# A graph transformer kernel: where the 160 scatters of edge counts stand among the phases

**Profiler page.** One profiled execution on the slowest core, in us unless ns is written; L12 is line 12 of the kernel. 1 busy time (PEld: TensorE's weight loads), 2 busy tenths in 40 slices (PEclk: granted clock), 3 DMA queues, 4 the chain that ended last, 5 costly groups with the idle time before them and its releaser, 6 DMA issues. The chain is left out here.

```text
span 2678.4 us, 31969 instructions
## 1 busy us (share of the span) xinstructions
PE 2187.2 (82%) x12453; PEld 1936.1 (72%) x12453; DVE 1113.0 (42%) x1486; ACT 564.6 (21%) x898; POOL 1203.1 (45%) x684
## 2 busy tenths in 40 slices
PE   4999879686883445999589999998598985799997
PEld 4988878586883444999566666663598985689896
DVE  7676757620338854322125555554513104111111
ACT  4221223310201002100024333343201012122221
POOL 2187878432324373544558888877123200111121
PEclk9999989898895675999799999997799975899999
DMA  6655566797730111442147777776522139487963
GB/s 231 243 110 103 100 169 146 93 102 143 141 67 1 32 16 40 137 98 40 1 152 237 233 236 229 238 232 215 214 75 86 64 123 362 139 280 260 319 210 55
DMA packets 251219, 399.91 MB, mean 149 GB/s; under 512 B 145607, under 2 KB 169950, under 8 KB 244706
## 3 DMA queue, kind: packets, MB, share of 16 engines
q1 hardware_dynamic: 78252, 271.62, 28.9%
q0 software_dynamic: 148512, 58.56, 15.1%
q10 hardware_dynamic: 24342, 68.19, 8.8%
HBM read 248.06 MB, written 149.54 MB: 148 GB/s over the span
## 5 line engine op out<-in xcount | busy, mean ns | idle before, releaser
L76 PE MATMUL ps<-rh,wh 128*128 128x418 f32 x1344 | 500.5, 372 | 127.0 <-DVE rl L1358 65.1
L77 PE MATMUL ps<-rl,wh 128*128 128x418 f32 x1344 | 478.5, 356 | 0.0
L78 PE MATMUL ps<-rh,wl 128*128 128x418 f32 x1344 | 477.9, 356 | 0.0
L218 POOL DMA_INDIRECT cnt_flat<-edge_counts x160 | 325.5, 2034 | 280.9 <-DMA cnt_flat<-edge_counts 226.4
L210 POOL DMA_INDIRECT w_flat<-edge_weights x160 | 338.1, 2113 | 195.9 <-DMA w_flat<-edge_weights 106.8
L76 PE MATMUL ps<-wh,rh 128*128 128x256 f32 x1280 | 369.8, 289 | 48.9 <-DVE xres L813 22.7
L76 PEld LDWEIGHTS ps<-rh,wh 128*128 128x128 f32 x1344 | 257.1, 191 | 181.1 <-issue 104.7
L78 PE MATMUL ps<-wh,rl 128*128 128x256 f32 x1280 | 366.5, 286 | 0.0
L77 PE MATMUL ps<-wl,rh 128*128 128x256 f32 x1280 | 366.5, 286 | 0.0
L76 PEld LDWEIGHTS ps<-wh,rh 128*128 128x128 f32 x1280 | 248.0, 194 | 52.0 <-DVE xres L813 24.3
L77 PEld LDWEIGHTS ps<-rl,wh 128*128 128x128 f32 x1344 | 258.5, 192 | 7.1 <-issue 3.6
(11 more groups left out here) (333 smaller groups left out, 3421.1 us busy)
## 6 DMA issues: line engine op xcount, KB each, us to landing
raw<-moe SPq DMA_DIRECT2D x64, 512.0 KB, 5.3
moe_hi<-wh SPq DMA_DIRECT2D x64, 512.0 KB, 2.6
moe_lo<-wl SPq DMA_DIRECT2D x64, 512.0 KB, 4.1
expert_high<-moe_hi SPq DMA_DIRECT2D x16, 1376.0 KB, 14.5
expert_low<-moe_lo SPq DMA_DIRECT2D x16, 1376.0 KB, 18.8
w_flat<-small_rows POOLq DMA_DIRECT2D x4, 4096.0 KB, 26.7
raw<-w_flat POOLq DMA_DIRECT2D x24, 512.0 KB, 5.5
expert_high<-moe_hi SPq DMA_DIRECT2D x8, 1536.0 KB, 24.8
```

What stands on the lines that cost most here:

```text
L76: pe.matmul(out, lh, rh, start=first, stop=False)
L77: pe.matmul(out, lh, rl, start=False, stop=False)
L78: return pe.matmul(out, ll, rh, start=False, stop=last)
L218: pool.indirect_dma_start(out=cnt_flat[:, :], out_offset=bass.IndirectOffsetOnAxis(ap=self.c_index[:, t:t + 1], axis=0), in_=self.count[:, ...
```

**Old kernel.**

- time, median of 3 runs: 2697.95 us (2693.39 to 2704.46)
- the profiled execution's own time: 2680.17 us
- its span: 2678.4 us
- TensorE busy (matmul): 2187.2 us, 82%
- VectorE busy: 1113.0 us, 42%
- GpSimd busy: 1203.1 us, 45%
- scatters of counts: 160, together 325.5 us, mean 2034 ns, idle before them 280.9 us

**Computes.**

```python
xn = layernorm(x)
x = x + L0_gnn(xn, W from scatter-add of edge_weight at (src, dst)) + L0_mix(xn)      # linear attention
x = x + L0_ffn(layernorm(x))                                                         # int8 product
xn = layernorm(x)
def L1_gnn(x, edge_index, W, b):
    row, col = edge_index with self loops
    h = x @ W.T + b
    norm = deg[row] ** -0.5 * deg[col] ** -0.5
    return segment_sum(norm[:, None] * h[col], row, num_segments=n)
x = x + L1_gnn(xn) + L1_mix(xn)                     # attention by random features
x = x + L1_ffn(layernorm(x))                        # eight experts, two for each token
```

**Change tried.** Only the table of shares is changed; the code and the order of the scatters stay. An entry n of a list is the number of scatters issued at the nth place of the phase: in "sparse" beside each item, in "ffn8" once ahead of the products and then behind each of the eight multiplies, in "vh" once behind the four splits, in "fa" behind each of the 72 pieces of expert weights. The totals go from 6, 32, 58 and 64 to 12, 24, 50 and 74.

```diff
-        COUNT_SHARES = {"sparse": [0, 0, 0, 2, 0, 2, 0, 2], "ffn8": [16] + [2] * 8, "vh": [58], "fa": ([1] * 8 + [0]) * 8}
+        COUNT_SHARES = {"sparse": [0, 0, 0, 4, 0, 4, 0, 4], "ffn8": [20, 1, 1, 1, 1, 0, 0, 0, 0], "vh": [50],
+                        "fa": ([1] * 8 + [2]) * 2 + [1] * 54}
```

**Predicted.** TensorE was taken to pace the sparse product and random features, with GpSimd's scatters ending two phases between them. Terms -31.2 - 1.5 - 14 + 12.6 + 0.5 gave about -34 us: 2664 us, range 2651 to 2681.

**Effect.** Change in run time: -1.2%.

The changed kernel takes 2666.56 us (median of 4 runs, 2658.94 to 2671.81) against 2697.57 us before: ratio 0.988, 95% interval 0.9857 to 0.9904, about 31 us faster.

The account below looks back on a forecast made before the run.

Parts of the forecast that it names:

- the rows of the tail: End of the graph rows: with fifty scatters the last issues at 1306.26, not 1337.45, taking 31.2 us off the path.
- The int8 tail: End of the int8 products: without the last two scatters the phase ends near 987.5, against 1001.8: 14 us gained.
- The loss in the sparse product: Sparse product: two more scatters push each pair's DMA chain by about 8.5 us; TensorE stalls 2.8, then 9.8: 12.6 us lost.
- The step that failed: Sparse product: TensorE needs items 4 and 6 at 736.9 and 764.1; their splits, at 731.2 and 759.7, get pushed back.
- The clock at the start of the features: TensorE's restart after the graph rows: a better clock may add an estimated 1.5 us of gain.
- The features: Random features: one or two more scatters per pair of heads fall into GpSimd's waits, costing 0.5 us.
- slower case: Whole kernel: int8 phase keeps its length, sparse product loses 25 us or more, features pay 10: 2704 us; slower given 0.02.

**Why the prediction was right in its sum, and where its terms were off.**

The prediction was 2664 us (2651 to 2681), faster; measured were 2666.56 us.

**The cause of the gain.** Two phases ended with scatters of counts on GpSimd, on which everything else waited. In the graph rows they came one after the other, each about 3.9 us behind the last, while all other engines had finished. With eight fewer there (58 to 50) that phase took 307.1 us in place of 336.9. That move alone, with the eight put into the random features, made the kernel 29 us faster (ratio 0.9898). The forecast counted the rows of the tail (1337.45 - 1306.26 = 31.2 us), and the mechanism was right and the size within 1.4 us.

**The int8 tail** was forecast at 14 us, the time by which the scatters behind the last two multiplies hold up GpSimd's last multiply and the end of the phase. From TensorE's last product to the next phase it shrank from 24.2 to 8.9 us, 15.3 us; taking away only the four scatters behind the last two multiplies shortened the phase by 14.2 us. What the forecast left out is the loop ahead of that tail: from the first column scale to the last it took 72.6 us in place of 77.6. In both traces small operations of VectorE run long while a multiply of GpSimd runs, as here in the kernel before:

```profile
916.19 1.99 POOL L218 DMA_INDIRECT cnt_flat<-edge_counts  x1 [2.44 <-DMA cnt_flat<-edge_counts]
...
917.12 4.01 DVE L1448 TENSOR_SCALAR ffn_scratch<-cst,col 128x128 f32<-128x128 f32 x1
917.41 3.63 POOL L1468 TENSOR_TENSOR tmp<-tmp 128x1254 f32<-128x1254 f32 x1
```

Alone this scale takes 0.29 us; here it ends at 921.13, just after the multiply at 921.04. The five such long rows of lines 1441 and 1448 before add up to 13.5 us over their usual 0.29 us, and the five after to 9.3 us. The six traces fall into two groups. With twelve scatters behind the first six multiplies the loop took 77.6, 78.9 and 79.1 us, and its long rows came to 13.5, 14.2 and 14.4 us over; with four there it took 72.6, 71.6 and 72.6 us, and the long rows came to 9.3, 7.9 and 9.3 us. So that fewer scatters shorten the loop is shown by the runs (in each kernel with four, four more stand ahead of the loop), and that it goes by these long rows is argued from their size. The Trainium skill (SBUF — State Buffer, section "SBUF: two separate sides") states that VectorE's instructions of some kinds (its two-port modes, or two inputs in SBUF beside a GpSimd instruction that reads SBUF) and GpSimd's exclude each other from a port pair that they share: the one that starts first holds it for its whole instruction, and the other waits. That the scale ends with the multiply agrees. The order doesn't show so plainly: the scale's row starts 0.29 us ahead of the multiply's, while a scatter of GpSimd is running, and yet it is the scale that ends last.

**The loss in the sparse product.** TensorE works through eight items of weights here. They come in pairs from chains of accumulating DMAs that GpSimd issues, and the change puts two more scatters ahead of the second chain and two more ahead of the third. The loss was forecast at 12.6 us, as idle time of TensorE of 2.8 us ahead of item 4 and 9.8 us ahead of item 6. Measured: 18.8 us longer. The idle times were 6.1 and 7.2 us, 13.3 in all, so that this sum was near, but not its steps. The step that failed is what TensorE waits for. The forecast took the split of the item that it needs; it waited for the eviction that empties its banks, which VectorE's program has only behind the split of the next item. Item 4 was split by 755.6, the eviction ended at 760.07, and TensorE restarted at 760.12. Item 6 was split by 792.3, the eviction ended at 796.40, and TensorE restarted at 796.50. The row of this second eviction in the kernel before:

```profile
762.34 1.52 DVE L1284 SCALAR_TENSOR_TENSOR xres<-ps,bcol,xres 128x1254 f32<-128x1254 f32 x1
```

It ended at 763.86, and TensorE began item 6 at 764.02: there were 0.2 us to spare, and not the 4.4 us between the item's split (759.7) and the time at which it was needed (764.1). Counted from the first completing DMA, the extra scatters pushed the chain of DMAs by 8.1 us for one pair and 8.2 us more for the next (8.5 each were forecast), and this eviction and the start of item 6 came 16.6 us later. The second thing left out is the clock: behind the second stall TensorE ran at half clock first, which cost about 2.3 us. Together these are 18.9 us, against the 18.8 us measured. What TensorE lost earlier, to the slower clock at its start (0.72 of full speed in one stretch of 4 us) and behind the first stall, adds nothing by these rows, since item 6 had to wait for the eviction anyway. That the place of the scatters is the cause is shown: with 2, 2 and 8 in place of 4, 4 and 4 at the same totals the phase takes 112.9 us and has no stall, and the ratio falls from 0.988 to 0.9829.

**The clock at the start of the features** was forecast to give back 1.5 us, a term for which no row was given. TensorE idled 6.19 us in place of 37.51 and still began at half clock:

```profile
1332.37 0.55 PE L77 MATMUL ps<-rl,wh 128*128 128x418 f32 x1
1332.71 0.55 PE L78 MATMUL ps<-rh,wl 128*128 128x418 f32 x1
```

These matmuls start 0.35 us apart, where at full clock it is 0.19 us. The stretch from the load to GpSimd's first split took 18.3 us, before 18.1: the term was zero.

**The features** were forecast to take the ten extra scatters for 0.5 us, and took 545.5 us against 547.1: right for this change. The reason given, that each falls into a wait of GpSimd, holds only as long as there are waits. The change uses them up, so that GpSimd no longer waits for TensorE after the first pair of heads. With 80 scatters the phase took 562.2 us: TensorE ended 538 us after its start, GpSimd only after 558 us.

Together: -29.8 - 20.0 + 2.2 + 18.8 - 1.7 = -30.5 us, where -34 us were forecast. The larger gain in the int8 loop and the larger loss in the sparse product cancelled for the most part. That was luck, and the agreement of the sum says less than it seems to: the int8 phase with its layer norm was off by 4 us, the sparse product by 6 us the other way. The forecast's slower case of 2704 us is also a little above its own terms: with no gain in the int8 phase, 25 us lost in the sparse product and 10 in the features they give 2700 to 2702 us.

**What to carry to other kernels.**

Where a background job is shared out over phases, look at the end of each phase for the last engine that works: what stands in that tail costs its full pace (here 3.9 us for each scatter in the graph rows). What stands beside a longer engine costs nothing as long as the job's own engine still has waits to fill: the random features took up to 76 scatters for nothing, and with 80 they took 16 us more. In a phase with a chain that feeds the limiting engine, put the job behind the last link of the chain, not between links. And follow the consumer's whole queue: an engine that waits for one late item holds up the frees of buffers that stand behind that wait.

**What the runs showed of the hardware that was not expected.**

- An idle time of 6.1 to 7.2 us is enough for TensorE to come back at half clock (granted 0.50, matmuls 0.35 us apart, not 0.19), and the restart after 6.2 us was no faster than after 37.5 us (18.3 and 18.1 us to the same point). The Trainium skill (TensorE: Matmul & The Clock Gate, section "Part 1: The HAM clock gate (the "warmup" mystery)") states that this clock gate has two levels, 1.2 GHz when idle and 2.4 GHz when busy. The matmuls agree, 0.35 and 0.19 us apart; the 0.72 to 0.92 of some stretches are means over several us.
- A VectorE operation that takes 0.29 us alone took 4.01 us beside a multiply of GpSimd and ended with it.
- The program from the start to the first completing DMA of the sparse product, the same in all kernels, took 675.2 to 699.2 us in six executions. Such a spread is as large as a term of the sum, so single spans can't be compared where stretches can.
